# An LSTM over gathered neighbours: sigmoids, i*g and h kept in PSUM, and matmuls ordered bank by bank

**Trace summary.** The page is one execution under the profiler, slowest core; times in us unless marked ns, Lnnn a source line. Parts: engine busy times, 40 slices in busy tenths (PEclk is TensorE's granted clock), DMA queues, the critical chain, the costliest instruction groups (busy, mean ns, idle before and its releaser), DMA issues.

```text
span 2943.4 us, 42081 instructions
## 1 busy us (share of the span) xinstructions
PE 2390.5 (81%) x14660; PEld 1497.9 (51%) x14660; DVE 1908.3 (65%) x3255; ACT 1310.7 (45%) x1659; POOL 2240.1 (76%) x2062
## 2 busy tenths in 40 slices
PE   7988888888888888888888888888888888888885
PEld 4655555555555555555445555555555555555554
DVE  6766666666666666666676666666666666666667
ACT  4544444444444444444444444444444444444444
POOL 6777777777777777777477777777777777777774
PEclk9999999999999999999999999999999999999998
DMA  8666666666666666666466666666666666666663
GB/s 261 180 187 187 188 189 187 188 188 187 188 188 187 188 187 188 188 188 187 143 222 188 188 187 186 188 188 187 188 188 187 188 188 187 188 187 187 187 187 113
DMA packets 191953, 550.66 MB, mean 187 GB/s; under 512 B 40256, under 2 KB 55232, under 8 KB 191936
## 3 DMA queue, kind: packets, MB, share of 16 engines
q0 software_dynamic: 160768, 524.42, 61.8%
q1 hardware_dynamic: 30352, 25.24, 2.7%
q10 hardware_dynamic: 816, 0.79, 0.1%
HBM read 529.34 MB, written 20.97 MB: 187 GB/s over the span
## 4 chain that ended last, share of the span: by engine, by line
POOL 52%; issue 42%; PE 2%; DVE 2%; DMA 1%; ACT 0%; POOLq 0%; SPq 0%; ACTq 0%; DVEq 0%
POOL rows L278 51%; PE ps L341 2%; POOL cg L262 1%; DVE rows L593 1%; DVE cg L637 0%; DMA idx<-in_src 0%; PE ps L378 0%; DMA rows<-table,stage 0%; DVE stats L711 0%; POOLq L294 0%; DMA cg<-in_x,idx 0%; DVE x_in L707 0%; PE ps L427 0%; PE ps L423 0%; DVE prod L632 0%
## 5 line engine op out<-in xcount | busy, mean ns | idle before, releaser
L278 POOL DMA_INDIRECT rows<-table,stage x1984 | 2168.0, 1093 | 612.5 <-issue 609.1
L519 ACT ACTIVATE sig<-ps 128x1536 f32<-128x1536 f32 x496 | 720.1, 1452 | 1532.4 <-PE ps L341 1530.3
L378 PE MATMUL ps<-ident,rows 128*128 128x128 f32 x7936 | 972.6, 276 | 501.0 <-DMA rows<-table,stage 501.0
L378 PEld LDWEIGHTS ps<-ident,rows 128*128 128x128 f32 x7936 | 858.7, 140 | 739.7 <-issue 693.5
L632 DVE TENSOR_TENSOR prod<-sig,cg 128x1024 f32<-128x1024 f32 x496 | 607.9, 1226 | 963.5 <-ACT cg L521 963.5
L341 PE MATMUL ps<-h_hi,w_hi 128*128 128x512 f16 x2048 | 776.8, 379 | 3.1 <-DVE h_lo L614 2.6
L341 PE MATMUL ps<-h_lo,w_hi 128*128 128x512 f16 x2048 | 776.9, 379 | 0.0
L341 PE MATMUL ps<-h_hi,w_lo 128*128 128x512 f16 x2048 | 776.9, 379 | 0.0
L606 DVE TENSOR_TENSOR h_lo<-h,h_hi 128x512 f16<-128x512 f32 x512 | 355.1, 694 | 17.4
L599 DVE SCALAR_TENSOR_TENSOR h<-sig,tanc 128x512 f32<-128x512 f32 x512 | 350.6, 685 | 0.0
L637 DVE TENSOR_TENSOR cg<-prod 128x512 f32<-128x512 f32 x496 | 349.8, 705 | 0.0
(11 more groups left out here) (71 smaller groups left out, 345.1 us busy)
## 6 DMA issues: line engine op xcount, KB each, us to landing
rows<-table,stage POOLq DMA_INDIRECT x1984, 3.7
table<-rows SPq DMA_DIRECT2D x32, 512.0 KB, 6.5
x_in<-in_x SPq DMA_DIRECT2D x8, 256.0 KB, 5.3
h_rows<-prod SPq DMA_DIRECT2D x8, 256.0 KB, 2.3
out<-x_in SPq DMA_DIRECT2D x8, 256.0 KB, 2.3
cg<-in_x,idx POOLq DMA_INDIRECT x32, 5.9
w_in<-in_L_gnn_conv_whh SPq DMA_DIRECT2D x2, 256.0 KB
cg<-h_rows,idx POOLq DMA_INDIRECT x32, 3.2
```

The source lines that it names most:

```text
L278: nc.gpsimd.indirect_dma_start(rows[:, slot, b, :], None, table[layer], bass.IndirectOffsetOnAxis(stage[:, j, b:b + 1].bitcast(u32), 0)).t ...
L378: last = nc.tensor.matmul(ps[:, bank + q, blk(b)], rows[:, slot, b, blk(q)], ident[:, :], start=b == 0, stop=False, is_transpose=True, ski ...
L519: nc.scalar.activation(sig[:, j % SIGSLOTS, :, :], ps[:, bank:bank + 3, :], ACT.Sigmoid, scale=1.0 / Z_SCALE)
```

**Starting point.**

| what | value |
|---|---|
| median of 3 runs | 2946.13 us (2942.56 to 2947.04) |
| span of the profiled execution | 2943.4 us |
| TensorE matmul busy | 2390.5 us (81%) |
| VectorE busy | 1908.3 us (65%) |
| ScalarE busy | 1310.7 us (45%) |
| GpSimd busy | 2240.1 us (76%) |
| chain of waits | GpSimd 52%, issue 42%, TensorE 2%, VectorE 2%, DMA 1% |
| mean DMA rate | 187 GB/s |

**Reference program.**

```python
def step(carry, x_t):
    h, c = carry
    g = x_t @ wih.T + h @ whh.T + b
    i, f, gg, o = jnp.split(g, 4, axis=-1)
    c = jax.nn.sigmoid(f) * c + jax.nn.sigmoid(i) * jnp.tanh(gg)
    h = jax.nn.sigmoid(o) * jnp.tanh(c)
    return ((h, c), None)
...
msgs = x[src].reshape(n, d, c)
aggr = _lstm_last(jnp.swapaxes(msgs, 0, 1), wih, whh, bih, bhh)
return aggr @ wl.T + bl + x @ wr.T
...
h = jax.nn.relu(sage_conv(x, src, ...conv1))
x = _layernorm(x + sage_conv(h, src, ...conv2), axis=-1)
```

**Patch.** ScalarE writes the sigmoids back into the PSUM banks that they came from. VectorE forms i*g and h in PSUM too, f*c goes to a tile in SBUF, and `h_start` comes after `h_split` of the tile before. TensorE transposes and multiplies one bank at a time, in the order f, i, g, o, and signals f and i together, then g, then o. It waits for `c_ready` of two tiles earlier before the f bank, and for `h_ready` of two tiles earlier before the o bank, where it waited for `acts_ready` before all four. `rows_free` is signalled after the o transposes.

```diff
 def gates_step(layer, t):
...
+            pe.wait_ge(c_ready, tile - 1)
+            from_rows(F_BANK)
+            gate(layer, WHH, j, bank, F_BANK, False)
+            from_rows(I_BANK)
+            gate(layer, WHH, j, bank, I_BANK, False).then_inc(fi_psum, 1)
+            from_rows(G_BANK)
+            gate(layer, WHH, j, bank, G_BANK, False).then_inc(g_psum, 1)
+
+            pe.wait_ge(h_ready, tile - 1)
+            from_rows(O_BANK).then_inc(rows_free, 1)
+            gate(layer, WHH, j, bank, O_BANK, False).then_inc(o_psum, 1)
...
 def act_step(layer, t):
...
-            nc.scalar.activation(sig[:, j % SIGSLOTS, :, :], ps[:, bank:bank + 3, :], ACT.Sigmoid,
-                                 scale=1.0 / Z_SCALE)
-            nc.scalar.activation(cg[:, NT + j % 2, :], ps[:, bank + 3, :], ACT.Tanh,
-                                 scale=1.0 / Z_SCALE).then_inc(acts_ready, 1)
-            tanh_c(tile - 1, (j - 1) % NT)
+            act.wait_ge(fi_psum, tile + 1)
+            nc.scalar.activation(ps[:, bank:bank + 2, :], ps[:, bank:bank + 2, :], ACT.Sigmoid,
+                                 scale=1.0 / Z_SCALE).then_inc(fi_ready, 1)
+            act.wait_ge(g_psum, tile + 1)
+            nc.scalar.activation(cg[:, NT + j % 2, :], ps[:, bank + G_BANK, :], ACT.Tanh,
+                                 scale=1.0 / Z_SCALE).then_inc(g_ready, 1)
+            act.wait_ge(o_psum, tile + 1)
+            nc.scalar.activation(ps[:, bank + O_BANK, :], ps[:, bank + O_BANK, :], ACT.Sigmoid,
+                                 scale=1.0 / Z_SCALE).then_inc(o_ready, 1)
+            tanh_c(tile, j)
...
 def h_start(tile, j):
-    nc.vector.scalar_tensor_tensor(h32[:, j % 2, :], sig[:, j % SIGSLOTS, 2, :], H_SCALE, tanc[:, j % 2, :],
-                                   ALU.mult, ALU.mult).then_inc(h32_ready, 1)
+    o = ps[:, j % 2 * NQ + O_BANK, :]
...
+    nc.vector.scalar_tensor_tensor(o, o, H_SCALE, tanc[:, j % 2, :], ALU.mult, ALU.mult
+                                   ).then_inc(h32_ready, 1)
...
 def h_split(tile, j):
+    h32 = ps[:, j % 2 * NQ + O_BANK, :]
     dve.wait_ge(h32_ready, tile + 1)
-    nc.vector.tensor_copy(h_hi[:, tl(j)], h32[:, j % 2, :]).then_inc(hi_ready, 1)
+    nc.vector.tensor_copy(h_hi[:, tl(j)], h32).then_inc(hi_ready, 1)
     dve.wait_ge(hi_ready, tile + 1)
+    nc.vector.tensor_tensor(h_lo[:, tl(j)], h32, h_hi[:, tl(j)], ALU.subtract).then_inc(h_ready, 1)
...
 def state_step(layer, t):
...
-            nc.vector.tensor_tensor(prod[:, j % 2, :, :], sig[:, j % SIGSLOTS, 0:2, :],
-                                    cg[:, j:g + 1:g - j, :], ALU.mult).then_inc(prod_ready, 1)
-            h_start(tile - 1, (j - 1) % NT)
...
-            nc.vector.tensor_tensor(cg[:, j, :], prod[:, j % 2, 0, :], prod[:, j % 2, 1, :], ALU.add
-                                    ).then_inc(c_ready, 1)
+            dve.wait_ge(fi_ready, tile + 1)
+            nc.vector.tensor_tensor(fc[:, j % 2, :], f, cg[:, j, :], ALU.mult).then_inc(fc_ready, 1)
+
+            dve.wait_ge(g_ready, tile + 1)
+            nc.vector.tensor_tensor(i, i, cg[:, NT + j % 2, :], ALU.mult).then_inc(ig_ready, 1)
...
+            nc.vector.tensor_tensor(cg[:, j, :], i, fc[:, j % 2, :], ALU.add).then_inc(c_ready, 1)
 
             nc.vector.tensor_copy(stage[:, j, :], idx[:, j * BPT:(j + 1) * BPT, t + 1]).then_inc(staged, 1)
             h_split(tile - 1, (j - 1) % NT)
+            h_start(tile, j)
```

More of the change, by code:

```diff
@@ L39, in sage_lstm_resnorm_kernel @@
     ROWSLOTS = 4
-    SIGSLOTS = 4
     W_SCALE = 2.0 ** 4
@@ L45, in sage_lstm_resnorm_kernel @@
     GATE = [1, 0, 3, 2]
+    F_BANK, I_BANK, O_BANK, G_BANK = range(4)
     EPS = 1e-5
@@ L64, in sage_lstm_resnorm_kernel @@
         h1_tmp = sb("h1_tmp", [P, 2, TILE])
-        h32 = sb("h32", [P, 2, TILE])
         h_hi = sb("h_hi", [P, N], fp16)
@@ L69, in sage_lstm_resnorm_kernel @@
         cg = sb("cg", [P, NT + 2, TILE])
-        sig = sb("sig", [P, SIGSLOTS, 3, TILE])
-        prod = sb("prod", [P, 2, 2, TILE])
+        fc = sb("fc", [P, 2, TILE])
+        h1_out = sb("h1_out", [P, 4, TILE])
         tanc = sb("tanc", [P, 2, TILE])
@@ L96, in sage_lstm_resnorm_kernel @@
         H1SLOTS = 4
-        h1_out = prod[:, :, :, :].rearrange("p a b n -> p (a b) n")
         PARTS = ((w_hi, 0), (w_lo, 0), (w_hi, 1))
@@ L126, in sage_lstm_resnorm_kernel @@
         in_hi = sem("in_hi")
-        first_gate_read = sem("first_gate_read")
         in_split = sem("in_split")
@@ L132, in sage_lstm_resnorm_kernel @@
         biasT_ready = sem("biasT_ready")
-        gates_ready = sem("gates_ready")
-        acts_ready = sem("acts_ready")
-        prod_ready = sem("prod_ready")
+        fi_psum = sem("fi_psum")
+        g_psum = sem("g_psum")
+        o_psum = sem("o_psum")
+        fi_ready = sem("fi_ready")
+        g_ready = sem("g_ready")
+        o_ready = sem("o_ready")
+        fc_ready = sem("fc_ready")
+        ig_ready = sem("ig_ready")
         c_ready = sem("c_ready")
@@ L335, in table_rows, with gate @@
                     last.then_inc(table_psum, 1)
[L337 to L344, removed]
+            def gate(layer, group, j, bank, q, start):
+                for m, (w, part) in enumerate(PARTS):
+                    last = nc.tensor.matmul(ps[:, bank + q, :], w[:, layer, group, blk(q)],
+                                            (h_hi, h_lo)[part][:, tl(j)],
+                                            start=start and m == 0, stop=m == 2, skip_group_check=True)
+                return last
             def first_step(layer):
@@ L350, in first_step @@
                         pe.wait_ge(in_gathered[j], 16 * BPT * (layer + 1))
-                        if layer == 1 and j >= 2:
-                            pe.wait_ge(first_gate_read, layer * NT + j - 1)
                         for b in range(BPT):
@@ L358, in first_step @@
                         continue
+                    tile = layer * TILES + j
+                    bank = j % 2 * NQ
                     pe.wait_ge(in_split, layer * NT + (j + 1 if layer == 1 or j >= 2 else (j + 1) * NQ))
                     if j >= 2:
-                        pe.wait_ge(acts_ready, layer * TILES + j - 1)
-                    gates(layer, WIH, j, j % 2 * NQ, True)
+                        pe.wait_ge(c_ready, tile - 1)
+                    gate(layer, WIH, j, bank, I_BANK, True).then_inc(fi_psum, 1)
+                    gate(layer, WIH, j, bank, G_BANK, True).then_inc(g_psum, 1)
+                    if j >= 2:
+                        pe.wait_ge(h_ready, tile - 1)
+                    gate(layer, WIH, j, bank, O_BANK, True).then_inc(o_psum, 1)
             def gates_step(layer, t):
@@ L370, in gates_step, with from_rows @@
                     slot = j % ROWSLOTS
[L372 to L376, removed]
+                    def from_rows(q):
                         for b in range(BPT):
@@ L380, in gates_step @@
                                                     is_transpose=True, skip_group_check=True)
-                    last.then_inc(rows_free, 1)
-                    pe.wait_ge(h_ready, tile - NT + 1)
-                    gates(layer, WHH, j, bank, False)
+                        return last
+                    pe.wait_ge(gathered[slot], (16 * BPT) * (layer * LOOPED // ROWSLOTS
+                                                            + (t - 1) * (NT // ROWSLOTS) + j // ROWSLOTS + 1))
+                    pe.wait_ge(c_ready, tile - 1)
+                    from_rows(F_BANK)
[4 more added lines that the diff above has]
+                    gate(layer, WHH, j, bank, G_BANK, False).then_inc(g_psum, 1)
+                    pe.wait_ge(h_ready, tile - 1)
+                    from_rows(O_BANK).then_inc(rows_free, 1)
+                    gate(layer, WHH, j, bank, O_BANK, False).then_inc(o_psum, 1)
             def all_steps(layer):
@@ L419, in _ @@
             for j in range(NT):
-                pe.wait_ge(acts_ready, TILES if j >= 4 else TILES - 1)
+                if j == 0:
+                    pe.wait_ge(h_ready, TILES - 1)
+                if j == NQ:
+                    pe.wait_ge(h_ready, TILES)
                 for m, (w, part) in enumerate(PARTS):
@@ L442, in _ @@
             for k in range(NT):
-                pe.wait_ge(acts_ready, 2 * TILES if k >= 4 else 2 * TILES - 1)
-                pe.wait_ge(h_ready, 2 * TILES - NT + k + 1)
+                pe.wait_ge(h_ready, 2 * TILES - 1 if k < NQ else 2 * TILES)
                 for b in range(BPT):
@@ L475, in _, with tanh_c @@
                 weights_high(n)
-            def tanh_c(tile, j, reused=True):
+            def tanh_c(tile, j):
                 act.wait_ge(c_ready, tile + 1)
-                if reused:
-                    act.wait_ge(h32_ready, tile - 1)
                 nc.scalar.activation(tanc[:, j % 2, :], cg[:, j, :], ACT.Tanh).then_inc(tanc_ready, 1)
@@ L493, in act_first, with first_gate @@
                     bank = j % 2 * NQ
[L494 to L509, removed]
```

(69 more changed lines are left out.)

**Effect.** Change in run time: -9.9%.

The changed kernel takes 2653.99 us (median of 4 runs, 2652.72 to 2655.57) against 2946.59 us for the kernel before in the same session. The ratio is 0.9009, with a 95% interval of 0.8997 to 0.9022: 292.6 us less.

What follows compares the result with a forecast made beforehand. GpSimd's four gathers per tile were taken to set the pace: 2946 - 284 = 2662 us, plus 10 us for tiles where the o bank's wait doesn't fit, gives 2672 us, between 2645 and 2765.

Steps and rivals of the forecast that it cites:

- The term for the held gathers: GpSimd's gathers: no longer held by VectorE products of two SBUF inputs, they save 1984 x 0.143 = 284 us.
- TensorE close behind: TensorE needs about 4.6 us per tile, close to 5.04; switching between transposes and gate matmuls four times costs something.
- The o bank's wait for h: TensorE's o bank waits for h of two tiles earlier: about 3.5 us against some 4.5 us; 10 us added.
- The strongest way to a slower kernel: Bank waits miss TensorE's turn, lengthening its 4.6 us per tile by 1.15 to 5.75: 3015 us; chance of slower 0.05.

**Why the prediction was right.**

The kernel was predicted at 2672 us, between 2645 and 2765; it takes 2654.0 us.

**Main cause.** GpSimd's gathers set the pace of both kernels, and a gather that began while VectorE worked on two SBUF inputs, with more than 0.13 us of that instruction left, was held: it ended 0.82 us after the instruction (0.81 to 0.83 in all 695 held gathers between 300 and 1300 us, over three kernels; 13 that began in the first 0.05 us of such an instruction went free), where a free one takes 0.945 us in all. In the kernel before this befell one gather of the four of each tile, always in the product of (f, i) with (c, g), by 0.58 us on average. With one input of every such instruction in PSUM, the gathers' mean fell from 1093 to 945 ns, 292.6 us in all, and the time fell by 292.6 us. Swapping a single operand of f*c back to SBUF brought back 89.0 us of time and 87.6 us in the gathers; with all operands back in SBUF it was 239.4 and 237.1 us, the new order of the engines notwithstanding. The prediction took it that a single PSUM input is enough to free a gather. No row of the kernel before could show that, since no VectorE instruction of its loop reads PSUM; the swap in f*c shows it. Which access of the gather is held stays open.

**The term for the held gathers** was put at 1984 x 143 ns = 284 us, with 950 ns for a free gather read from a few rows. The free gather is 945 ns, which makes 1984 x 148 = 293 us. Nothing of the holding was left over.

**TensorE close behind.** The prediction feared that switching between transposes and gate matmuls four times per tile would cost something. It didn't: TensorE's wait for gathered rows fell from 1.01 us per tile to 215.3/496 = 0.43, as much as the tile got shorter (5.61 to 5.02 us), so by this estimate it still needs some 4.6 us. It is the next limit, 0.4 us away.

**The o bank's wait for h.** The prediction had 3.5 us for the path from the g bank's end to h_lo and some 4.5 us of room, and added 10 us for tiles where it wouldn't fit. It fits all through the loop. The timeline after, with g's last matmul of one tile, h_lo of the tile before, and the first transposes of the next tile's o bank:

```profile
2000.88 0.38 PE L342 MATMUL ps<-h_lo,w_hi 128*128 128x512 f16 x1
...
2004.13 0.69 DVE L614 TENSOR_TENSOR h_lo<-ps,h_hi 128x512 f16<-128x512 f32 x1
...
2006.37 0.60 PE L377 MATMUL ps<-ident,rows 128*128 128x128 f32 x4
```

The g bank ends at 2001.26 and h_lo at 2004.82, 3.56 us later, close to the forecast; TensorE gets to the o bank another 1.55 us later, so the room is 5.11 us. TensorE's waits after (us in total, times, longest us) have a single one for h_lo at the transposes:

```profile
PE ps L377 <- DMA rows<-table,stage: 215.3, 476, 0.8
PE ps L342 <- DVE h_lo L614: 6.6, 8, 2.4
...
PE ps L377 <- DVE h_lo L614: 5.1, 1, 5.1
```

These 10 us, which weren't needed, and the 8.6 us by which the gathers' term was too small make up the 18 us between forecast and measurement.

**The strongest way to a slower kernel**, a wait for the banks that TensorE can't absorb (3015 us), is real, but the release by banks removes it. With the wait for h moved ahead of the first bank the kernel took 3829.8 us, at the same 945 ns per gather. So the change needs both halves: the operands in PSUM bring the gain, and the bank-wise release keeps PSUM from becoming the new limit.

**Who holds whom.** With one operand of f*c back in SBUF, the gathers that began inside f*c were held, and the kernel took 0.18 us more per tile. The Trainium skill's page "SBUF — State Buffer", section "Who interferes with whom", says that a VectorE instruction with two SBUF inputs contends with a GpSimd instruction that reads SBUF; this run agrees. The Trainium skill's page "SBUF — State Buffer" says in its section "SBUF: two separate sides" that whichever of the two starts first gets the shared ports for the whole instruction and that the other fully blocks. Of a gather that runs first, no run here shows a whole product blocked: with two SBUF inputs in i*g, all 200 of these products between 300 and 1300 us began 0.20 to 0.65 us into a gather and took 0.70 us. GpSimd's own additions, eight of them after the last gather, do hold a product. The first three rows are from the kernel with two SBUF inputs in i*g, the last two from the kernel before (start us, duration us):

```profile
2610.13 9.82 POOL L303 TENSOR_TENSOR x_in<-x_in,bl 128x512 f32<-128x512 f32 x8
2611.33 0.69 DVE L640 TENSOR_TENSOR fc<-ps,cg 128x512 f32<-128x512 f32 x1 [0.78 <-ACT ps L522]
2612.00 8.51 DVE L643 TENSOR_TENSOR ps<-w_in,cg 128x512 f32<-128x512 f32 x1
...
2900.45 10.81 DVE L637 TENSOR_TENSOR cg<-prod 128x512 f32<-128x512 f32 x1
2900.85 9.86 POOL L301 TENSOR_TENSOR x_in<-x_in,bl 128x512 f32<-128x512 f32 x8
```

The i*g that began during the second addition ends only 0.56 us after the eighth, while f*c, with f in PSUM, takes its usual 0.69 us. In the kernel before, c has two SBUF inputs and was held for 10.81 us though its recorded start lies 0.40 us ahead of the first addition; there the trace differs from the page's rule on who goes first.

**What to carry to other kernels.**

When GpSimd issues indirect DMAs back to back, compare the lengths of single ones, not their mean: two lengths, with the long ones all beginning inside one VectorE instruction, are a held gather, and giving that instruction a PSUM input removes it. What counts is which gather starts inside which instruction and how much of that is left, so freeing one instruction may move the next gather into another; here all that could be met were changed together. Keeping values in PSUM lengthens the time that a bank is taken, so release banks one by one, in the order in which their last readers finish.

**What the runs showed of the hardware that was not expected.**

In these runs only the very start of a gather was open to being held. A swap that gave i*g two SBUF inputs, at a place where i*g overlaps the later part of a gather in every tile, cost nothing (2653.99 us in both kernels). With all operands in SBUF, h_lo with its two SBUF inputs began 0.07 to 0.12 us after a gather's start in 124 cases between 300 and 1300 us, and none of these gathers was lengthened. In the same kernel 12 gathers that began within the first 0.05 us of i*g or f*c weren't held either; these products took 0.73 to 0.77 us instead of 0.69 and ended 0.72 us after the gather's start. So there the gather seems to have gone first, and to have kept the product waiting for some 0.03 us (an estimate, 0.72 - 0.69). In the kernel before nothing was held by the cast of h from SBUF to SBUF: it ran inside a gather in each of 107 tiles between 300 and 900 us, begun 0.12 us after the gather, at 0.41 us, and the gather kept its 0.95 us.

The reverse is seen on the small copy of indices from SBUF to SBUF in the changed kernel. Between 300 and 1300 us, 45 copies began up to 0.52 us after a gather's start and took 0.16 us. Another 146 began 0.52 to 0.77 us after, and every one of them ended together with the gather (within 0.01 us), so that they took from 0.42 us down to 0.17; the nine that began later took 0.16 us again. So something in the later part of a gather holds this copy to the gather's end, while the gather itself isn't lengthened; the copy's mean rose from 205 to 275 ns, at no cost in time. A product with two SBUF inputs isn't held there: 35 of the i*g named above began 0.53 to 0.65 us into a gather and took 0.70 us. Which access of the gather does it stays open.
